# Where a row score stands among the key scores of an attention kernel

### What is the reference?

```python
x = x + tanh(g_xattn) * attention(layernorm(x), ctx_1024)   # 8 x 512 x 256, 16 heads of 16, 1024 keys
x = x + tanh(g_ffn) * ffn(layernorm(x))                     # top-1 of 8 experts, 256 -> 1024 -> 256

# attention
q = x @ Wq
k, v = split(concat(mem, x) @ Wkv)            # 512 memory keys and 512 own keys
dots = einsum('bhid,bhjd->bhij', q, k) * d ** -0.5
dots = where(j_idx > i_idx + mem_len, -inf, dots)
out = einsum('bhij,bhjd->bhid', softmax(dots), v)
return out @ Wout + bout
```

### What does the change do?

In sixteenths with an even `h`, both key scores are issued and then the row score. In those with an odd `h` the order stays: first key score, row score, second key score. The last group (`g == 3`), which has only one key score in a sixteenth, is the same in both. No instruction is added or taken away, and the order within each PSUM ring stays.

```diff
                             for h in range(HQ):
                                 u = 4 * g + h
-                                key_scores(b, kind, q, u, 0)
+                                split_keys = 1 if h in (1, 3) else len(banks(g))
+                                for k in range(split_keys):
+                                    key_scores(b, kind, q, u, k)
                                 a = ahead(q, u, last)
                                 if a:
...
                                     row_scores(psA[rows_r.bank(kind, "max", q, u)], rows_r.reused(b, kind, "max", q, u), aq, ah, i)
-                                for k in range(1, len(banks(g))):
+                                for k in range(split_keys, len(banks(g))):
                                     key_scores(b, kind, q, u, k)
```

### Where does the old version spend its time?

How to read it: one execution, slowest core, us unless ns; L and a number is a source line. 1 busy time by engine, 2 the same in 40 slices (tenths; PEclk the granted TensorE clock), 3 DMA queues, 4 the chain that set the end, 5 groups by cost and what they waited for, 6 DMA issues and landing times. The chain is left out here.

```text
span 1153.0 us, 28275 instructions
## 1 busy us (share of the span) xinstructions
PE 1089.0 (94%) x8590; PEld 612.4 (53%) x8591; DVE 820.7 (71%) x1405; ACT 704.5 (61%) x1574; POOL 368.5 (32%) x389
## 2 busy tenths in 40 slices
PE   6999998999989989999999999999998699999997
PEld 4656663444443444443344444444443489989996
DVE  5653558777877878878877887887785277676664
ACT  4555644677677677766766766766768544534442
POOL 4343430213414424423422442441443232211111
PEclk9999997999999999999999999999999999999999
DMA  5689997586667658567585596586621676687662
GB/s 192 260 258 343 320 272 190 111 142 141 141 120 150 141 116 149 108 156 142 108 175 120 103 171 146 99 149 128 144 64 53 222 239 211 204 261 239 232 229 91
DMA packets 98408, 197.15 MB, mean 171 GB/s; under 512 B 18397, under 2 KB 59039, under 8 KB 92192
## 3 DMA queue, kind: packets, MB, share of 16 engines
q1 hardware_dynamic: 94928, 187.77, 65.0%
q0 software_dynamic: 3408, 8.46, 2.0%
HBM read 136.71 MB, written 55.13 MB: 166 GB/s over the span
## 5 line engine op out<-in xcount | busy, mean ns | idle before, releaser
L129 DVE TENSOR_REDUCE nm<-psA 128x1 f32<-128x640 f32 x500 | 492.9, 1019 | 129.3 <-PE psA L124 126.9
L1180 ACT ACTIVATE wide<-psS 128x512 f32<-128x512 f32 (+1 forms) x896 | 452.7, 573 | 170.9 <-PE psS L1226 166.4
L1226 PE MATMUL psS<-W 104*128 104x512 bf16 (+3 forms) x1024 | 301.2, 343 | 8.7 <-ACT wide L1180 7.2
L1238 PE MATMUL psO<-wide,W 128*32 128x512 f32 (+3 forms) x2048 | 225.9, 524 | 2.7 <-POOL wide L1047 2.6
L122 PE MATMUL psA<-W 96*128 96x512 bf16 x500 | 193.5, 387 | 22.3 <-DVE nm L129 20.3
L1047 POOL TENSOR_SCALAR_AFFINE_SELECT wide<-wide 128x512 f32<-128x512 f32 x128 | 78.6, 635 | 360.2 <-ACT wide L1180 360.1
L1226 PEld LDWEIGHTS psS<-W 104*128 104x128 bf16 x1024 | 87.2, 98 | 182.6 <-ACT wide L1180 137.2
L1570 ACT ACTIVATE wide<-fH,b1T 128x128 f32<-128x128 f32 x312 | 89.3, 369 | 116.2 <-PE fH L1698 112.2
L123 PE MATMUL psA<-W 96*128 96x128 bf16 x500 | 150.6, 301 | 0.0
L1698 PE MATMUL fH<-hh,W 128*128 128x128 bf16 x1872 | 119.2, 221 | 2.8 <-DVE hh L1611 2.8
L1698 PEld LDWEIGHTS fH<-hh,W 128*128 128x128 bf16 x1872 | 112.4, 99 | 5.3 <-issue 3.5
(11 more groups left out here) (200 smaller groups left out, 1099.9 us busy)
## 6 DMA issues: line engine op xcount, KB each, us to landing
W<-w_split SPq DMA_DIRECT2D x39, 1024.0 KB
W<-qk_parts SPq DMA_DIRECT2D x192, 128.0 KB, 5.0
qk_parts<-part SPq DMA_DIRECT2D x16, 1152.0 KB, 7.1
v_quads<-vs SPq DMA_DIRECT2D x8, 2048.0 KB, 7.8
W<-v_quads SPq DMA_DIRECT2D x32, 512.0 KB, 6.8
stage<-in_L_ffn_w_dram SPq DMA_DIRECT2D x32, 512.0 KB, 4.6
W<-qk_parts SPq DMA_DIRECT2D x192, 64.0 KB, 4.4
w_split<-W SPq DMA_DIRECT2D x16, 512.0 KB, 5.2
```

Source lines behind the costliest of these rows:

```text
L129: return dve.tensor_reduce(c[f"nm{q % 2}"][:, i, h:h + 1], ps[:, 0:TM + (i + 1) * P], AX.X, ALU.max, negate=True)
L1180: act.activation(pr[g % 2][:, h, 512 * k:512 * k + width(bank)], psS[cols_r.bank(kind, "exp", q, u, k)][:, 0:width(bank)], ACT.Exp).then_i ...
L1226: ins = pe.matmul(ps[:, at:at + nq], ks[q][0:SROWS + MROWS, h, kb * P:(kb + 1) * P], qs[q][0:SROWS + MROWS, h, q0:T], start=True, stop=True)
L1238: ins = pe.matmul(psO[32 * h:32 * h + 32, q0:T], vq[q][:, kb, h, :], pr[g % 2][:, h, at:at + T - q0], start=kb == 0, stop=kb == KB - 1)
```

### How long did it take before?

| | before |
|---|---|
| time, median of 3 runs | 1155.74 us (1155.34 to 1156.58) |
| the profiled execution | 1154.8 us, span 1153.0 us |
| TensorE matmul busy | 1089.0 us, 94% |
| VectorE busy | 820.7 us, 71% |
| ScalarE busy | 704.5 us, 61% |
| GpSimd busy | 368.5 us, 32% |
| mean granted TensorE clock | 0.988 |

### Faster or slower?

Run time stayed within half a per cent, up by 0.48%.

| | before | after |
|---|---|---|
| time, median of 5 runs | 1155.74 us (1155.34 to 1156.58) | 1161.68 us (1160.48 to 1162.2) |
| ratio | | 1.0048, 95% interval 1.0033 to 1.0062 |
| span of the profiled execution | 1153.0 us | 1160.4 us |
| TensorE / VectorE / ScalarE busy | 1089.0 / 820.7 / 704.5 us | 1093.1 / 818.0 / 701.3 us |
| mean granted TensorE clock | 0.988 | 0.988 |

The change made the kernel 5.9 us slower. Busy time by stretch, for 90 us of attention in the changed kernel (columns PE, PEld, DVE, ACT, POOL), answers to the earlier trace rows: almost nothing is to be seen there, 0.27 us less TensorE work in the same time.

What follows compares the result with a forecast made beforehand. TensorE was taken as the limit in attention, busy 86.25 of 90 us. About half of 32 quads at 0.2 us gave 3.2 us, less something for the stage's ends: +2.8 us, 1158.5 us, range 1151.5 to 1163.5 us.

Steps and rivals of the forecast that it cites:

- the values about 0.2 us later: First group of a quad: a second key score of 0.22 us ahead of the first row score delays the values about 0.2 us.
- about half of the 32 quads: Attention quads where the first group's chain is delayed: about half of 32, 16 x 0.2 = 3.2 us slower.
- the ends of the stage: Quads at the two ends of attention: something less than the 3.2 us, leaving +2.8 us.
- quads in which VectorE has a backlog: Other quads, where row scores wait 0.95 and 0.46 us for VectorE's other work: nothing counted there.
- only TensorE's idle time can move: Attention: what can move is TensorE's 3.75 us of idle in 90 us (four quads), much of it in the first group.
- most of the stage keeps its time: Attention: most of the stage, where TensorE's queue runs without gaps, should keep its time.
- The way to the other side: Key score filling VectorE's waits feeds ScalarE sooner: 0.22 us saved in each of 32 quads, 1148.7 us; chance of faster 0.22.

### Why was the prediction right?

The forecast was slower, 1158.5 us with a range of 1151.5 to 1163.5 us; measured were 1161.68 us. The direction and the mechanism were right, and a count in the sum was too small. A stretch is here the time from the start of one block of values (L1238) to the start of the next; a quad has seven, and the first holds `h` of 2 and 3 of the first group and the start of the second group.

- Main cause, shown: in the first group of a quad, one key score of 0.22 us now stands ahead of the row score at `h == 2`. VectorE is idle and waits for that row score, takes its maximum and the next one back to back, and the third row score after it waits for the second of these maxima, with the values behind it. With only this key score moved ahead the kernel took 1160.33 us against 1156.79 us (ratio 1.0040, 1.0023 to 1.0058); with all others moved and this one left in place, 1156.23 us (ratio 0.9996, 0.9984 to 1.0008).
- The forecast had the values about 0.2 us later in such a quad. Measured were 0.22 us in batch 3, quad 1, and 0.215 us in the mean of quads 0, 1 and 3.
- The forecast had this delay in about half of the 32 quads, 16 x 0.2 = 3.2 us, less 0.4 us for the ends of the stage. This count was the term that was off: 23 quads had the delay, and the term measured 4.95 us. They are quads 0 and 1 of every batch but the very first quad, which has no block of values at its start (15), quad 3 of batches 1 to 6 (6), and quads 2 and 3 of batch 0 (2). In the traces it is 5.85 us from the first values to the last. Falls of TensorE's granted clock are in that: one that only the changed kernel has adds 1.46 us to its stretch, and the stretch behind it gives some of this back. Without the falls I estimate 4.9 us: the 4.95 us, and two smaller effects below that nearly cancel. The time moved by 5.94 us (0.33% to 0.62% by its interval, 3.8 to 7.2 us) where 2.8 us were forecast.
- That nothing is to be counted in quads in which VectorE has a backlog was half true. In quad 2 it held, with a first stretch of 6.02 us before and after in five of six batches. In quad 3 it failed. TensorE waited for VectorE there, 0.55 us, but VectorE had itself waited 0.19 us for the row score just ahead; after the change the waits are 0.77 and 0.41 us. A wait for VectorE is backlog only if VectorE has no gap since the row score in question.
- That only TensorE's idle time can move was too simple. From the first values to the last TensorE was idle for 28.9 us before, 13.9 us of it in first stretches, but in quads 0 and 1 it was only 0.04 us a stretch, and these lost 0.22 us each all the same.
- That most of the stage keeps its time was right: of the seven stretches three (the second, fifth and sixth) agree to 0.002 us before and after in the mean of batches 1 to 6 of every quad.
- The way to the other side was a key score that feeds ScalarE sooner and so saves 0.22 us in every quad. It was seen only in the third stretch of quad 2, where ScalarE's exponentials end last and 0.17 us were saved in each of the five batches without a clock fall there. Against it, the fourth stretch of quad 1 lost 0.16 us in each of seven batches: there too VectorE idles for the delayed row score, and the next row score waits for its maximum. With the key score of the main cause left in place and all others moved, these third stretches give back 1.03 us and these fourth stretches cost 1.14 us.
- The delay goes through VectorE: with the maxima cut to 512 keys in both orders, quads 0 and 1 differ by 0.06 us in place of 0.22 us. The times there, 1131.45 and 1133.46 us, differ by 2.0 us, which is within their intervals, so this rests on the stretches alone. Quad 3 still lost 0.21 us, since there TensorE reaches the waiting row score before even a maximum of 0.69 us ends.

The Trainium skill, PSUM — Partial Sum Buffer, section Engine vs sequencer instructions, says that the queues of VectorE and ScalarE are strictly first in, first out and that TensorE's matmuls start and complete in program order. The traces agree: no matmul passed the row score that waited 0.77 us for VectorE, though ScalarE stood idle for 0.86 us for the key scores behind it. The Trainium skill, VectorE: DVE Perf Modes, section The perf-mode tier table, gives the reduction only its slowest mode, and the section Specifications has the engine's clock as 0.96 GHz; my estimate from this page, at one element a cycle, is 1.04 ns an element. The traces agree too: 640 elements took 0.819 us and 1024 took 1.215 us in the mean, 1.03 ns for each further element.

### What carries over to other kernels?

In a queue that is taken in order, ask of every instruction whether a consumer is idle for its result when it starts. What feeds an idle consumer whose result comes back to the same queue should stand first, even if the queue's engine looks like the limit, busy for 86 of 90 us here; where the consumer was still at work, half a microsecond of delay cost nothing here. And count the places from the consumer's own gaps, for each kind of iteration, rather than from the waits of the engine that it feeds.

### What did the runs show of the hardware?

- Outside the places described, the same stretch took the same time to 0.002 us in two programs, in the mean of six batches. Differences of 0.06 us a quad, which the time of a whole kernel hides, can be read from such stretches.
- In the middle of attention the granted clock fell to half, 1.2 GHz, for some microseconds, with TensorE busy all through, at different places: in the kernel before in the second stretch of batch 4, quad 2 (4.53 us where it is else 2.90), and in the changed kernel in the same stretch and again in batch 7 (4.36 us). Such a fall added 1.46 and 1.63 us to these stretches, part of which the next gave back. All three came right behind the first stretch of quad 2, in which TensorE idles most: it was busy for 3.60 of the last 5 us before the fall in the kernel before, and for 3.77 of 5 and 3.62 of 4.9 us before the two in the changed kernel. The same stretch of other batches has no fall behind it, so what decides stays open. The kernels with one place moved and with all others moved show none in these stretches; the latter has one at the end of attention (batch 7, quad 3, sixth stretch, 1.19 us more). So two traced executions can differ by over a microsecond for this alone. By busy time (column PEclk after the five engines) in the kernel before:
```profile
596.50:598.50 2.00, 2.00 (x10) 0.81 (x7) 0.30 (x1) 0.60 (x1) 0.00 (x0) 0.50 0.89 270
```
and in the changed kernel:
```profile
877.90:879.30 1.40, 1.40 (x7) 0.43 (x4) 0.00 (x0) 0.52 (x2) 0.00 (x0) 0.50 0.58 187
```
- Row maxima over 512 keys (0.69 us) in place of 640 to 1024 (0.82 to 1.21 us) gave 2.2% (1131.45 against 1156.79 us) in a kernel whose matmul engine was busy 94% of the span and VectorE 71%.
